# A graph layer on one core: the direction masks are applied after the edges are turned, and the sorted groups are placed earlier

## The chip, the cores and the metric

The kernel runs on one core of one Trainium2 chip. TensorE (PE) multiplies, with its weight loads shown apart as PEld; VectorE (DVE), ScalarE (ACT) and GpSimd (POOL) work element by element; SyncE (SP) starts transfers. POOL here issues the indirect DMAs that scatter. The metric is the time of one execution on the device, in microseconds (us).

## The reference

One layer of a graph network: 12,500 nodes of 64 features, 400,000 edges with a source `row`, a target `col` and 64 features of their own; the edges come sorted by `col`.

```python
h = relu(layernorm(x))
edge_in  = concat([h[col], edge_attr])                 # 128 features an edge
out_mask, in_mask = (row < col), (row > col)
flow_out = segment_sum(mlp2(edge_in, Wo1, bo1, Wo2, bo2) * out_mask, row)
flow_in  = segment_sum(mlp2(edge_in, Wi1, bi1, Wi2, bi2) * in_mask, row)
x = x + mlp2(concat([flow_in, flow_out]), Wn1, bn1, Wn2, bn2)
# mlp2(h) = relu(relu(h @ W1 + b1) @ W2 + b2), 128 hidden, 64 out
```

## The kernel before

`prepare` normalises the nodes, projects them through the node half of both first layers (`proj`, kept in DRAM) and makes, for each group of 512 edges, the keys that the edge phase needs. `row_keys` holds two 16-bit keys for each edge: the row's slot, and the target relative to the group's smallest. It works in 14 steps over the nodes; from step 7 on each step also makes one block of 128 groups' columns.

`edge_phase` walks through 782 positions, one group of 512 edges each, as a software pipeline: every engine has its own loop over the positions, written out by hand, with semaphores between them. The steps of a group are: DVE writes `masked` (line 1101), the 64 features of each edge twice, side by side, once times the in mask and once times the out mask; PE transposes it into PSUM (`ps_t`, line 1244); ACT copies that to `maskedT` (line 1303); PE multiplies by the edge weights and adds the node half, picked from a window of `proj` by a one-hot matrix (lines 1268 and 1271); ACT applies relu (`hidden`, line 1333); PE multiplies by the second layer (line 1258); ACT applies relu (`both`, line 1318) and writes the bias for the next group (line 1322); DVE picks the direction of each edge (line 1124, the message).

Then a group is summed by row in one of two ways. 574 groups are scattered: DVE builds `same` (line 1139), four 128x128 matrices of equal rows; PE adds up equal rows (line 1280); ACT copies the sums to `flow_sb` (line 1340); DVE computes the addresses `slot_u` (line 1183); POOL issues four indirect DMAs of 128 rows (line 1392) that add to four tables in DRAM. `flow_sb` and `slot_u` have seven buffers (`FLOWS`), and they are given free when the DMAs have landed; this is the queue in front of POOL. The other 208 groups are sorted: ACT counts ranks (`signs`, line 1365), DVE makes permutation matrices (`place_of`, line 1175), PE puts the messages in order (line 1231), and they go to DRAM (`stash`). When a batch of such groups is complete, units multiply it into sums that stay in SBUF: DVE makes a one-hot matrix (`hot`, line 1093), PE multiplies (line 1211), DVE takes the sums (lines 1061 to 1069).

`Plan` sets the order. `SPACING` says in every how many positions one is a sorted group, for seven batches (six of 32, one of 16). The units of a batch start seven positions after the batch's last group and are spread evenly until the next batch's, the last one's until four positions before the end. Before, the first batch goes one in 3 positions, the next five one in 3.63, the last one in 5. Counting the plan's own lists: the first units stand at position 101, up to there 34 sorted and 67 scattered groups; from 101 to 681 there are 4.3 units a position; the last batch's units fill positions 759 to 777, 11.4 to each of the 23 positions left.

SP loads ahead, four groups deep: the edges, the keys (spread over all 128 partitions), the window. The window's load waits until the first layer of four groups earlier is done.

`node_phase` then adds the four tables and the kept sums and applies the last MLP.

Of the kernel before, what the change touches and what calls it, by code (L numbers as in the profile page):

```python
# [6 lines left out]
P = 128  # L7
# [4 lines left out]
U16 = mybir.dt.uint16  # L12
I16 = mybir.dt.int16
# [17 lines left out]
SPACING = (3,) + 5 * (3.63,) + (5,)  # L31
# [20 lines left out]
SAMES = 5  # L52
BOTHS = 3
MASKEDS = 3
# [180 lines left out]
def gnn_kernel(nc, x, src, dst, ea, Wo1, bo1, Wo2, bo2, Wi1, bi1, Wi2, bi2, Wn1, bn1, Wn2, bn2, out):  # L235
# [9 lines left out]
    row_keys = dram("row_keys", (sh.blocks * P, 2 * GROUP), U16)  # L245
    order_keys = dram("order_keys", (sh.sorted_blocks * P, GROUP))
# [7 lines left out]
    with ExitStack() as ctx:  # L254
# [29 lines left out]
        with ExitStack() as edges:  # L284
# [6 lines left out]
                    proj, row_keys, order_keys, key_cols, bases, pieces[:-LATE], tables_zeroed, x_sb, sums)  # L291
            edge_phase(nc, sh, plan, keep, ea, proj, row_keys, order_keys, stash, tables, pieces[-LATE:],
# [61 lines left out]
def prepare(nc, sh, keep, x, src, dst, Wo1, bo1, Wo2, bo2, Wi1, bi1, Wi2, bi2, Wn1, bn1, Wn2, bn2,  # L354
            proj, row_keys, order_keys, key_cols, bases, pieces, tables_zeroed, x_sb, sums):
# [14 lines left out]
    with ExitStack() as ctx:  # L370
# [12 lines left out]
        rows_u = dst_i[:].bitcast(U16).rearrange("q b (k e) -> q b k e", k=2)  # L383
        dmin = sb("dmin", [P, NB])
# [14 lines left out]
        b_rest = sums[0:1, 100:103, :].rearrange("p j f -> p (j f)")[:, 0:B_END]  # L399
# [12 lines left out]
        third_row = sums[:, 96:99, :].rearrange("p j f -> p (j f)")[:, 0:P + 1].rearrange("p (m k) -> p m k", k=PARTS)  # L412
# [42 lines left out]
        key_stored = sem("key_stored")  # L455
# [24 lines left out]
        def _(sp):  # L480
# [17 lines left out]
            for s in range(steps):  # L498
# [24 lines left out]
            sp.dma_start(key_cols, key_col[:].rearrange("p g t -> p (g t)")).then_inc(key_stored, 16)  # L523
            sp.wait_ge(key_stored, 16)
# [3 lines left out]
            sp.wait_ge(rows_stored, 16)  # L528
# [46 lines left out]
        def _(act):  # L575
# [55 lines left out]

            def out_column(b):
# [9 lines left out]
            for s in range(steps):  # L642
# [241 lines left out]
def edge_phase(nc, sh, plan, keep, ea, proj, row_keys, order_keys, stash, tables, late_pieces,  # L884
# [6 lines left out]
    with ExitStack() as ctx:  # L891
# [10 lines left out]
        keys_sb = sb("keys_sb", [P, 4, 2, GROUP], U16)  # L902
        window = sb("window", [P, 4, HID], BF16)
        col = sb("col", [P, 4, 2 * TILES])
        masked = sb("masked", [P, MASKEDS, TILES, 2, FEAT])
# [40 lines left out]
        masked_made = sem("masked_made")  # L946
# [50 lines left out]
        def _(sp):  # L997
            for i in range(N):
                r, group = i % 4, plan.group[i]
                e0 = min(group * GROUP, sh.last_e0)  # L1000
                if i >= 4:
                    sp.wait_ge(masked_made, i - 3)
                sp.dma_start(edges_sb[:, r, :, :].rearrange("p t f -> p (t f)"),
                             ea[e0:e0 + GROUP, :].rearrange("(p t) f -> p (t f)", t=TILES)).then_inc(edges_in[r], 16)
                if i >= 4:
                    if plan.scattered[i - 3]:
                        sp.wait_ge(same_made, plan.scattered[i - 3])
                    sp.wait_ge(onehot_made, i - 3)
                if plan.is_sorted[i]:
# [37 lines left out]
        def _(dve):  # L1047
# [59 lines left out]
            mask(0)  # L1107
            for i in range(N + LAG + 1):
                j, e = i - LAG, i - LAG - 1
                r, front = i % 4, plan.at(i)  # L1110
# [16 lines left out]
                if plan.at(i + 1):  # L1127
                    mask(i + 1)
# [800 lines left out]
```

## Time and profile before

| | us |
|---|---|
| median of 3 runs | 4788.72 (4783.89 to 4793.62) |
| the profiled execution, its own time | 4777.44 |
| its span, first to last instruction | 4775.7 |
| busy in the span: PE, DVE, ACT, POOL | 4236.9, 3740.1, 3006.7, 3850.9 |

A busy time is the time in which the engine had an instruction running, whatever it waited for inside it; the shares are 89%, 78%, 63% and 81%. `prepare` takes the first 171 us, the edge phase ends near 4670 us, the node phase takes the rest. The mean granted TensorE clock is 0.973 of full speed.

### The profile page before, as it was taken

Reading aid. Unit: us, or ns where it says so; the run is one execution under the profiler, and the core shown is the slowest. Engines: PE = TensorE matmul, PEld = TensorE weight load, DVE = VectorE, ACT = ScalarE, POOL = GpSimd, SP = SyncE. Lnnn points to the kernel's source line nnn. Section 1 sums busy time; section 2 is a strip of 40 time slices with the busy share of each in tenths; the row PEclk is TensorE's granted clock in tenths of the full one; section 3 lists DMA queues with packets and bytes.
Section 4 is the critical chain, followed back from the end, with each engine's and each line's share of the span. In section 5 each row is a group of like instructions: output and inputs, shape, how many; then the busy total and the mean of one; then the engine's idle time right before and its main releaser. Section 6 shows DMA issues by size and latency. Waiting matters only on the chain. (4 is left out here: it accounts for less than half of the span.)

```text
span 4775.7 us, 118625 instructions
## 1 busy us (share of the span) xinstructions
PE 4236.9 (89%) x35383; PEld 3566.1 (75%) x35383; DVE 3740.1 (78%) x14871; ACT 3006.7 (63%) x6309; POOL 3850.9 (81%) x2349
## 2 busy tenths in 40 slices
PE   5588789999999999999999999999999999999865
PEld 4466568778778777777887778777778878888753
DVE  7566578877787878878778887878878878888965
ACT  4588776666666666666666666666666665555222
POOL 5488888888888888888888888888888888888870
PEclk9899999999999999999999999999999999999987
DMA  8877777666766666766667667667666666666567
GB/s 302 242 140 140 127 136 124 119 117 116 131 121 115 121 115 114 130 122 116 118 114 130 120 116 121 118 108 135 117 111 123 121 123 107 105 110 113 74 130 253
DMA packets 955780, 622.53 MB, mean 130 GB/s; under 512 B 707552, under 2 KB 834789, under 8 KB 952812
## 3 DMA queue, kind: packets, MB, share of 16 engines
q1 hardware_dynamic: 496488, 488.65, 35.6%
q0 software_dynamic: 331296, 79.09, 28.8%
q10 hardware_dynamic: 127370, 47.16, 4.0%
q8 instruction: 307, 5.03, 0.4%
q14 instruction: 319, 2.61, 0.2%
HBM read 441.99 MB, written 172.56 MB: 129 GB/s over the span
## 5 line engine op out<-in xcount | busy, mean ns | idle before, releaser
L1392 POOL DMA_INDIRECT flow<-flow_sb,slot_u x2296 | 3760.0, 1638 | 723.0 <-issue 656.9
L1211 PE MATMUL ps_s<-tile_sb,hot 128*128 128x193 bf16 x14988 | 1517.3, 249 | 248.4 <-DVE hot L1093 187.1
L1211 PEld LDWEIGHTS ps_s<-tile_sb,hot 128*128 128x128 bf16 x14988 | 1282.3, 99 | 423.2 <-DVE hot L1093 355.9
L1093 DVE TENSOR_SCALAR hot<-count,offset 128x768 bf16<-128x768 uint16 (+5 forms) x3278 | 1091.1, 391 | 6.4 <-PE ps_s L1211 0.9
L1258 PE MATMUL ps_z<-w_second,hidden 128*128 128x128 f32 x6256 | 858.3, 281 | 62.6 <-ACT hidden L1333 61.8
L1258 PEld LDWEIGHTS ps_z<-w_second,hidden 128*128 128x128 f32 x6256 | 780.1, 196 | 88.3 <-ACT hidden L1333 87.2
L1268 PE MATMUL ps_h<-maskedT,w_edge 128*128 128x512 f32 x1564 | 825.7, 610 | 0.0
L1303 ACT ACTIVATE maskedT<-ps_t 128x512 f32<-128x512 f32 x782 | 460.1, 588 | 495.8 <-PE ps_t L1244 480.4
L1280 PEld LDWEIGHTS ps_f<-both,same 128*128 128x128 f32 x4592 | 604.8, 192 | 207.6 <-issue 183.2
L1333 ACT ACTIVATE hidden<-ps_h 128x512 f32<-128x512 f32 x782 | 460.9, 589 | 407.9 <-PE ps_h L1271 405.4
L1139 DVE SCALAR_TENSOR_TENSOR same<-keys_sb,col,tri 128x128 f32<-128x128 uint16 x2296 | 667.5, 343 | 0.0
L1365 ACT ACTIVATE signs<-order_sb,order_col 128x512 bf16<-128x512 f32 x832 | 591.5, 714 | 100.5 <-ACT in_order L1350 100.5
L1280 PE MATMUL ps_f<-both,same 128*128 128x64 f32 x4592 | 575.0, 268 | 0.6 <-ACT flow_sb L1340 0.6
L1101 DVE TENSOR_TENSOR masked<-edges_sb,cols 128x512 f32<-128x512 f32 x782 | 531.8, 680 | 9.1 <-DMA edges_sb<-in_edge_attr 8.9
L1124 DVE COPY_PREDICATED both<-cols,both 128x256 f32<-128x256 int16 x782 | 343.6, 439 | 233.5 <-ACT both L1318 232.5
L1318 ACT ACTIVATE both<-ps_z 128x512 f32<-128x512 f32 x782 | 463.0, 592 | 87.4 <-PE ps_z L1258 84.6
L1244 PE MATMUL ps_t<-ident,masked 128*128 128x128 f32 x3128 | 482.7, 278 | 36.2 <-DVE masked L1101 36.2
L1183 DVE TENSOR_SCALAR slot_u<-kept,spare 128x4 uint32<-128x4 f32 x574 | 141.1, 246 | 447.8 <-DMA flow<-flow_sb,slot_u 447.1
L1322 ACT ACTIVATE ps_z<-b_second 128x512 f32<-128x512 f32 x781 | 469.9, 602 | 24.7
L1244 PEld LDWEIGHTS ps_t<-ident,masked 128*128 128x128 f32 x3128 | 354.2, 143 | 57.1 <-DVE masked L1101 43.0
L1350 ACT ACTIVATE in_order<-ps_o 128x390 bf16<-128x390 f32 x416 | 206.9, 497 | 298.6 <-PE ps_o L1231 295.1
L1231 PE MATMUL ps_o<-parts_of,place_of 128*128 128x195 bf16 x3328 | 354.1, 248 | 37.0 <-ACT in_order L1350 35.4
(134 smaller groups left out, 3680.5 us busy)
## 6 DMA issues: line engine op xcount, KB each, us to landing
keys_sb<-row_keys SPq DMA_DIRECT2D x574, 256.0 KB
edges_sb<-in_edge_attr SPq DMA_DIRECT2D x782, 128.0 KB
order_sb<-order_keys SPq DMA_DIRECT2D x208, 256.0 KB
stash<-in_order ACTq DMA_DIRECT2D x208, 196.0 KB
tile_sb<-stash SPq DMA_DIRECT2D x104, 392.0 KB, 4.0
flow<-flow_sb,slot_u POOLq DMA_INDIRECT x2296
keys_sb<-row_keys SPq DMA_DIRECT2D x208, 128.0 KB
parts<-flow SPq DMA_DIRECT2D x56, 448.0 KB, 10.1
```

The lines of the kernel that those rows point to most:

```text
L1093: nc.vector.tensor_scalar(hot[:, u % HOT, needed], keep["count"][:, needed], offset[:, c % 2, at:at + 1], None, ALU.is_equal).then_inc(hot ...
L1101: nc.vector.tensor_tensor(masked[:, n % MASKEDS, :, :, :], edges_sb[:, n % 4, :, :].unsqueeze(2).to_broadcast([P, TILES, 2, FEAT]), cols[: ...
L1139: last = nc.vector.scalar_tensor_tensor(same[:, k % SAMES, t, :], keys_sb[:, r, 0, t * P:(t + 1) * P], col[:, k % 4, t:t + 1], tri[:], ALU ...
L1211: last = nc.tensor.matmul(ps_s[:, q % 3, side * SPAN:(side + 1) * SPAN], hot[:, u % HOT, b * P:(b + 1) * P], tile_sb[:, unit["lot"] % FIN, ...
L1244: last = nc.tensor.transpose(ps_t[:, t * P:(t + 1) * P], masked[:, a % MASKEDS, t, :, :].rearrange("p d f -> p (d f)"), ident[:])
L1258: last = nc.tensor.matmul(ps_z[:, t * P:(t + 1) * P], hidden[:, c % 2, t * P:(t + 1) * P], keep["w_second"][:], start=False, stop=(t == TI ...
L1268: nc.tensor.matmul(ps_h[:], keep["w_edge"][:], maskedT[:, b % 2, :], start=True, stop=False)
L1280: last = nc.tensor.matmul(ps_f[:, t * FEAT:(t + 1) * FEAT], same[:, k % SAMES, t, :], message(d)[:, t, :], start=True, stop=True)
L1318: act.activation(both[:, c % BOTHS, :, :, :].rearrange("p t d f -> p (t d f)"), ps_z[:], ACT.Relu).then_inc(both_made, 1)
L1322: act.activation(ps_z[:].rearrange("p (t n) -> p t n", t=TILES), keep["b_second"][:].unsqueeze(1).to_broadcast([P, TILES, 2 * FEAT]), ACT. ...
L1365: act.activation(signs[:, t % 2, :], order_sb[:, k % 2, :], ACT.Sign, bias=keep["order_col"][:, group, t:t + 1], accum_out=rank[:, k % 2, ...
L1392: pool.indirect_dma_start(out=tables[c], out_offset=bass.IndirectOffsetOnAxis(ap=slot_u[:, k % FLOWS, t:t + 1], axis=0), in_=flow_sb[:, k ...
```

## The change

The direction masks move behind the transposition. In `edge_phase`, ACT now writes `paired` (`pair`), the edge features twice and unmasked; PE transposes that; and DVE multiplies the transposed tile in PSUM by a mask with the edges along the free axis and writes `maskedT` (`choose`). ACT's copy of `ps_t` and DVE's `masked` are gone. The masks come as bytes: `prepare` makes them on ACT (`directions`, two activations for each of seven blocks, in steps 7 to 10), SP stores them to `dir_rows` in DRAM, and the edge phase loads them for each group with two more DMAs, each spread over 64 partitions.

PE's transposition of a group moves in its loop from ahead of the second layer to behind the first layer of the group before. DVE does `choose(i - 1)` first in its iteration i, ahead of the message; ACT does `pair(i + 1)` first in its own.

`SPACING` becomes 2.5 for the first batch and 3.68 for the next five; the last stays at 5. By the plan's own lists the first units then stand at position 85, up to there 34 sorted and 51 scattered groups; from 85 to 673 there are 4.2 to 4.3 units a position; the last batch's units start at 751, 8.5 to each of the 31 positions left.

```diff
-SPACING = (3,) + 5 * (3.63,) + (5,)
+SPACING = (2.5,) + 5 * (3.68,) + (5,)
...
+    dir_rows = dram("dir_rows", (sh.blocks * P, 2 * GROUP), U8)
...
+                    sp.wait_ge(dirs_made, 2 * NB)
+                    sp.dma_start(dir_rows.rearrange("(b q) k -> q b k", q=P),
+                                 dirs.rearrange("q b k e -> q b (k e)")).then_inc(rows_stored, 16)
...
+            def directions(b):
+
+                if b == 0:
+                    act.wait_ge(fields_made, 1)
+                for d, (scale, bias) in enumerate(((-1.0, 1.0), (1.0, 0.0))):
+                    act.activation(dirs[:, b, d, :].rearrange("q (t p) -> q p t", t=TILES),
+                                   out_r[:, b, :].rearrange("q (p t) -> q p t", t=TILES),
+                                   ACT.Copy, scale=scale, bias=bias).then_inc(dirs_made, 1)
...
+                if s >= COLS_FROM:
+                    for b in range(min((s - COLS_FROM) * 2, NB), min((s - COLS_FROM + 1) * 2, NB)):
+                        directions(b)
...
-                    sp.wait_ge(masked_made, i - 3)
+                    sp.wait_ge(paired_made, i - 3)
...
+                    sp.wait_ge(maskedT_made, i - 3)
+                for d in range(2):
+                    sp.dma_start(dir_sb[d * FEAT:(d + 1) * FEAT, r, :],
+                                 dir_rows[group:group + 1, d * GROUP:(d + 1) * GROUP]
+                                 .to_broadcast([FEAT, GROUP])).then_inc(keys_in[r], 16)
...
-            def mask(n):
-                group = plan.group[n]
-                dve.wait_ge(edges_in[n % 4], turns(n))
-                if n >= MASKEDS:
-                    dve.wait_ge(transposed, n - MASKEDS + 1)
-                nc.vector.tensor_tensor(
-                    masked[:, n % MASKEDS, :, :, :],
-                    edges_sb[:, n % 4, :, :].unsqueeze(2).to_broadcast([P, TILES, 2, FEAT]),
-                    cols[:, group, C_MASKS].rearrange("p (t d) -> p t d", d=2).unsqueeze(3)
-                    .to_broadcast([P, TILES, 2, FEAT]), ALU.mult).then_inc(masked_made, 1)
+            def choose(n):
+
+                dve.wait_ge(transposed, n + 1)
+                if n >= 2:
+                    dve.wait_ge(first_done, n - 1)
+                nc.vector.tensor_tensor(maskedT[:, n % 2, :], ps_t[:], dir_sb[:, n % 4, :],
+                                        ALU.mult).then_inc(maskedT_made, 1)
...
+                if plan.at(i - 1):
+                    choose(i - 1)
...
+            def pair(n):
+
+                act.wait_ge(edges_in[n % 4], turns(n))
+                if n >= PAIREDS:
+                    act.wait_ge(transposed, n - PAIREDS + 1)
+                act.activation(paired[:, n % PAIREDS, :, :, :], edges_sb[:, n % 4, :, :].unsqueeze(2)
+                               .to_broadcast([P, TILES, 2, FEAT]), ACT.Copy).then_inc(paired_made, 1)
+
+            pair(0)
...
-                if plan.at(a):
-                    act.wait_ge(transposed, a + 1)
-                    if a >= 2:
-                        act.wait_ge(first_done, a - 1)
-                    act.activation(maskedT[:, a % 2, :], ps_t[:], ACT.Copy).then_inc(maskedT_made, 1)
+                if plan.at(i + 1):
+                    pair(i + 1)
```

## Rows read from the trace of the kernel before

**Rows 1.** The page's costliest group of POOL: busy, mean ns | idle before, releaser.

```profile
L1392 POOL DMA_INDIRECT flow<-flow_sb,slot_u x2296 | 3760.0, 1638 | 723.0 <-issue 656.9
```

**Rows 2.** Waits, whole span: engine, line, waited for: us, times, longest.

```profile
DVE slot_u L1183 <- DMA flow<-flow_sb,slot_u: 447.1, 211, 6.9
POOL flow L1392 <- DMA flow<-flow_sb,slot_u: 40.5, 112, 3.5
POOL flow L1392 <- ACT flow_sb L1340: 13.9, 26, 2.5
```

**Rows 3.** Waits from 700 to 3900 us.

```profile
PE ps_s L1211 <- DVE hot L1093: 164.3, 195, 3.2
```

**Rows 4.** Stages: window, length, busy by engine (instructions), PE clock, DMA share, GB/s.

```profile
207.62:247.49 39.87, 33.37 (x231) 25.53 (x231) 25.90 (x115) 34.32 (x79) 33.47 (x22) 1.00 0.78 140
657.00:3935.00 3278.00, 3054.26 (x26089) 2588.07 (x26088) 2644.85 (x10894) 2179.38 (x4652) 2765.37 (x1683) 0.99 0.68 120
152.00:171.00 19.00, 0.00 (x0) 0.00 (x0) 0.06 (x1) 0.24 (x1) 2.61 (x1) 0.53 0.95 374
```

**Rows 5.** POOL in order of time, its first and last scatter: start, us, idle before.

```profile
196.84 1.77 POOL L1392 DMA_INDIRECT flow<-flow_sb,slot_u  x1 [11.08 <-issue]
...
4667.12 1.55 POOL L1392 DMA_INDIRECT flow<-flow_sb,slot_u  x1 [0.30 <-issue]
```

**Rows 6.** POOL in order of time: scatters that begin beside line 1101.

```profile
198.91 1.72 POOL L1392 DMA_INDIRECT flow<-flow_sb,slot_u  x1 [0.31 <-issue]
...
1541.74 2.00 POOL L1392 DMA_INDIRECT flow<-flow_sb,slot_u  x1 [0.31 <-issue]
...
4612.10 1.74 POOL L1392 DMA_INDIRECT flow<-flow_sb,slot_u  x1 [0.30 <-issue]
```

**Rows 7.** DVE in order of time, the same stretch as the middle of Rows 6.

```profile
1541.30 0.43 DVE L1124 COPY_PREDICATED both<-cols,both 128x256 f32<-128x256 int16 x1
1541.63 0.68 DVE L1101 TENSOR_TENSOR masked<-edges_sb,cols 128x512 f32<-128x512 f32 x1
```

**Rows 8.** POOL in order of time: scatters that begin beside line 1139.

```profile
200.94 1.55 POOL L1392 DMA_INDIRECT flow<-flow_sb,slot_u  x1 [0.30 <-issue]
...
4616.00 1.68 POOL L1392 DMA_INDIRECT flow<-flow_sb,slot_u  x1 [0.30 <-issue]
```

**Rows 9.** Groups by line (the last one from 400 to 4500 us).

```profile
L1101 DVE TENSOR_TENSOR masked<-edges_sb,cols 128x512 f32<-128x512 f32 x782 | 531.8, 680 | 9.1 <-DMA edges_sb<-in_edge_attr 8.9
L1303 ACT ACTIVATE maskedT<-ps_t 128x512 f32<-128x512 f32 x782 | 460.1, 588 | 495.8 <-PE ps_t L1244 480.4
L1322 ACT ACTIVATE ps_z<-b_second 128x512 f32<-128x512 f32 x781 | 469.9, 602 | 24.7
L1061 DVE TENSOR_REDUCE added_up<-ps_s 128x128 f32<-128x384 f32 (+1 forms) x289 | 155.5, 538 | 33.9 <-PE ps_s L1211 33.9
```

**Rows 10.** SP's queue in order of time: loads for sorted groups, one in three positions.

```profile
207.62 0.43 SPq L1016 DMA_DIRECT2D order_sb<-order_keys  x1
...
247.49 0.42 SPq L1016 DMA_DIRECT2D order_sb<-order_keys  x1
```

**Rows 11.** ACT in order of time, steps 8 to 11 of prepare.

```profile
110.78 0.70 ACT L634 ACTIVATE cols<-ps_col 128x512 int16<-128x512 f32 x1
111.35 0.69 ACT L635 ACTIVATE cols<-ps_col 128x512 int16<-128x512 f32 x1
...
114.48 0.91 ACT L609 ACTIVATE hT<-ps_hT 64x896 f32<-64x896 f32 x1 [0.17 <-PE ps_hT L815]
...
134.88 0.60 ACT L629 ACTIVATE key_col<-ps_col 128x512 int16<-128x512 f32 x1 [8.92 <-PE ps_col L830]
```

**Rows 12.** PE in order of time: first layer, then a transposition, one position.

```profile
1541.21 0.38 PE L1271 MATMUL ps_h<-onehot,window 126*128 126x512 bf16 x1
...
1544.64 0.60 PE L1244 MATMUL ps_t<-ident,masked 128*128 128x128 f32 x4
```

More of the change, by code:

```diff
@@ L12 @@
 U16 = mybir.dt.uint16
+U8 = mybir.dt.uint8
 I16 = mybir.dt.int16
@@ L52 @@
 SAMES = 5
+PAIREDS = 2
 BOTHS = 3
-MASKEDS = 3
 FLOWS = 7
@@ L290, in gnn_kernel @@
             prepare(nc, sh, keep, x, src, dst, Wo1, bo1, Wo2, bo2, Wi1, bi1, Wi2, bi2, Wn1, bn1, Wn2, bn2,
-                    proj, row_keys, order_keys, key_cols, bases, pieces[:-LATE], tables_zeroed, x_sb, sums)
-            edge_phase(nc, sh, plan, keep, ea, proj, row_keys, order_keys, stash, tables, pieces[-LATE:],
+                    proj, row_keys, dir_rows, order_keys, key_cols, bases, pieces[:-LATE], tables_zeroed, x_sb, sums)
+            edge_phase(nc, sh, plan, keep, ea, proj, row_keys, dir_rows, order_keys, stash, tables, pieces[-LATE:],
                        tables_zeroed, late_zeroed, x, x_sb, x_again, sums, sums_back, sorted_in, sorted_out)
@@ L354, in prepare @@
 def prepare(nc, sh, keep, x, src, dst, Wo1, bo1, Wo2, bo2, Wi1, bi1, Wi2, bi2, Wn1, bn1, Wn2, bn2,
-            proj, row_keys, order_keys, key_cols, bases, pieces, tables_zeroed, x_sb, sums):
+            proj, row_keys, dir_rows, order_keys, key_cols, bases, pieces, tables_zeroed, x_sb, sums):
     cols, ident, tri, pid, spare = (keep[k] for k in ("cols", "ident", "tri", "pid", "spare"))
@@ L383, in prepare @@
         rows_u = dst_i[:].bitcast(U16).rearrange("q b (k e) -> q b k e", k=2)
+        dirs_from = sums.shape[1] - 2 * NB * GROUP // (4 * FEAT)
+        dirs = sums[:, dirs_from:, :].rearrange("p j f -> p (j f)").bitcast(U8).rearrange(
+            "p (b k e) -> p b k e", k=2, e=GROUP)
+        assert dirs_from >= 82 + SORTED * TILES // FEAT
         dmin = sb("dmin", [P, NB])
@@ L398, in prepare @@
         b_row = sb("b_row", [1, B_END])
-        b_rest = sums[0:1, 100:103, :].rearrange("p j f -> p (j f)")[:, 0:B_END]
+        b_rest = sums[0:1, 60:63, :].rearrange("p j f -> p (j f)")[:, 0:B_END]
         b_parts = sb("b_parts", [1, 3, B_END], BF16)
@@ L411, in prepare @@
         proj_rest = sums[:, 0:56, :].rearrange("p j f -> p (j f)").rearrange("p (r m h) -> p r m h", r=2, h=HID)
-        third_row = sums[:, 96:99, :].rearrange("p j f -> p (j f)")[:, 0:P + 1].rearrange("p (m k) -> p m k", k=PARTS)
+        third_row = sums[:, 56:59, :].rearrange("p j f -> p (j f)")[:, 0:P + 1].rearrange("p (m k) -> p m k", k=PARTS)
         key_col = sb("key_col", [P, sh.groups, TILES], I16)
@@ L454, in prepare @@
         key_copied = sem("key_copied")
[L455 removed]
+        dirs_made = sem("dirs_made")
         flag_tr = sem("flag_tr")
@@ L881, in run_steps, with edge_phase @@
         step(turns, s)
-def edge_phase(nc, sh, plan, keep, ea, proj, row_keys, order_keys, stash, tables, late_pieces,
+def edge_phase(nc, sh, plan, keep, ea, proj, row_keys, dir_rows, order_keys, stash, tables, late_pieces,
                tables_zeroed, late_zeroed, x, x_sb, x_again, sums, sums_back, sorted_in, sorted_out):
@@ L1126, in _ @@
                         both[:, j % BOTHS, :, 0, :]).then_inc(message_made, 1)
-                if plan.at(i + 1):
-                    mask(i + 1)
                 if front:
-                    dve.wait_ge(keys_in[r], turns(i))
+                    dve.wait_ge(keys_in[r], 3 * turns(i))
                     if plan.scatters(i):
@@ L1238, in _ @@
                 units, behind = (plan.at_position[n] if plan.at(n) else [] for n in (i, i - 1))
-                if plan.at(a):
-                    pe.wait_ge(masked_made, a + 1)
-                    if a >= 1:
-                        pe.wait_ge(maskedT_made, a)
-                    for t in range(TILES):
-                        last = nc.tensor.transpose(
-                            ps_t[:, t * P:(t + 1) * P],
-                            masked[:, a % MASKEDS, t, :, :].rearrange("p d f -> p (d f)"), ident[:])
-                    last.then_inc(transposed, 1)
                 if plan.at(c):
@@ L1272, in _ @@
                                      start=False, stop=True).then_inc(first_done, 1)
+                if plan.at(a):
+                    pe.wait_ge(paired_made, a + 1)
+                    if a >= 1:
+                        pe.wait_ge(maskedT_made, a)
+                    for t in range(TILES):
+                        last = nc.tensor.transpose(
+                            ps_t[:, t * P:(t + 1) * P],
+                            paired[:, a % PAIREDS, t, :, :].rearrange("p d f -> p (d f)"), ident[:])
+                    last.then_inc(transposed, 1)
                 if plan.scatters(d):
```

12 lines of the change are left out of this document (5 added, 7 removed).

## The prediction

> **What bounds the kernel now.** I read POOL first, because the table of busy times leaves it in doubt: PE is busy for 89% of the span and POOL for 81%. POOL's group [rows 1] has 2296 scatters of 1.638 us and, ahead of them, 723.0 us of idle time, 656.9 of it "issue", time in which nothing was waited for: 0.31 us a scatter. From the start of the first scatter to the end of the last there are 4668.7 - 196.8 = 4471.8 us [rows 5]; 2296 x (1.638 + 0.31) = 4473. So POOL runs from end to end without a hole that matters. The waits [rows 2] say the same from the other side: it waited for ACT's `flow_sb` for 13.9 us in all, its 112 waits for a landing are 0.36 us each, which is the usual gap, and DVE stood for 447.1 us at `slot_u` until a buffer came back from POOL. The seven buffers are full nearly all the time.
>
> PE is next. From 657 to 3935 us the order goes from position 101 to 681, 580 positions of 5.65 us; PE is busy for 3054 of 3278 us, 5.27 a position [rows 4]. Most of its idle time is a wait for `hot`, 164.3 us [rows 3], behind a DVE that stands at `slot_u`. PE could go at some 5.3 us; POOL sets 5.65.
>
> The kernel gets faster, then, only if a scatter gets shorter, or if POOL starts earlier; it gets slower if POOL runs empty.
>
> **What makes a scatter long.** With DVE quiet at the end, one takes 1.55 us [rows 5]. Next I laid POOL's and DVE's order of time over each other. 419 scatters begin while line 1101 runs, or up to 0.35 us ahead of it; they take 1.815 us on average, the other 1877 take 1.597 (the first and the last of the 419 stand in [rows 6]). In the one in between, at 1541.74, the mask multiply had begun 0.11 us before [rows 7]: 2.00 us. Together that is 419 x (1.815 - 1.597) = 91 us. It isn't true of every instruction there: 363 scatters that begin inside `same`, with no mask multiply near, take 1.584 us [rows 8].
>
> The Trainium skill has a rule for this ("SBUF — State Buffer", section "Who interferes with whom"): a VectorE instruction with two inputs in SBUF contends with a GpSimd instruction that reads SBUF, and one with at most one input there, outside the two-port modes, does not. The slow scatters beside line 1101 agree; `same`, which also reads two tiles of SBUF, does not agree. By the rule `choose`, with one input in PSUM, would be free, and the sum would keep the whole 91 us.
>
> **The change part by part.** The terms are set against the profiled execution's own 4777.4 us.
>
> *The mask multiply goes:* 91 us at most. The message copy of line 1124 stands just ahead of it and stays, and some of these scatters begin inside it [rows 7]; I leave 6 us to it and take -85. `choose` itself isn't in the trace. If it holds a scatter as line 1101 does, the term is 0; if a scatter came down to 1.55 everywhere, it is 2296 x 0.088 = -200. `choose` reads one tile of SBUF less than line 1101, and the nearest instruction that reads PSUM, line 1061, is no longer for it: 538 ns for 384 elements against 680 for 512 [rows 9]. So I take 680 ns for `choose`: DVE's work stays as it is.
>
> *ACT:* `pair` for the copy to `maskedT`. The copy takes 588 ns, and 602 is what a 512-column copy out of SBUF takes at line 1322 [rows 9]: +0.01 us a position, hidden, ACT being busy for 2179 of 3278 us [rows 4]. Without that cover it would be 11 us.
>
> *The new wait:* DVE's iteration now begins with `choose`, and stands until PE has transposed the group before. Queued behind it are the message (PE's scatter sums and ACT's `part` copies wait for that), `same`, and at the end `hot`, for which PE waits. In the position shown the first layer ends at 1541.59 [rows 12]; the transposition, 0.60 us, would follow there, and `choose` after it, so that the message starts near 1542.9 and not at 1541.30 [rows 7]. 1.6 us late, of which 0.6 come back because no mask multiply follows: 1.0. But `hot` of this iteration is wanted by PE only behind its next transposition and scatter sum, a period later, and DVE works for 2645/580 = 4.56 us of 5.65. I cost it at 0. The cover is about 1 us a position; without it, 0.5 us a position over 580 is 290 us.
>
> *Loads:* two more DMAs a position on SP, 128 rows of 512 bytes, queued ahead of the keys and the window. SP runs four groups ahead, so they are hidden. The DMA engines are at 0.68 in this stage, and at 0.78 near 230 us [rows 4], where a scatter follows its predecessor just as closely. 0.
>
> *The first batch:* between the loads of [rows 10] lie three sorted groups, nine positions, in 39.87 us: 13.29 for two scattered and one sorted group, while the queue fills. ACT is busy for 34.3 us of it [rows 4]; the rest are waits in the sorted part. A scattered position costs ACT four activations of 512 columns and one of 256, at 0.59 to 0.60 for the long ones [rows 9], with starts some 0.1 us inside the one before [rows 11]: I estimate 2.4. A sorted one then has 8.5, and at one in 2.5 there are 1.5 x 2.4 + 8.5 = 12.1 us for 1.5 groups, 8.07 a group. POOL takes 7.5: its 39.87 - 33.47 = 6.4 us of gaps, at 0.30 each, are 21.3 scatters, 1.87 us from one to the next. It runs empty for 0.57 us a group, 48 groups: +27 (at the least 10, if ACT closes its waits; at the most 45).
>
> *After that* the queue starts empty, and POOL needs 2.68 x 4 x (1.638 - 0.037 + 0.31)/3.68 = 5.57 us a position, PE 5.3: it fills again. +5 for holes until then.
>
> *The start:* 14 activations in `prepare`. Two neighbours of that shape start 0.57 us apart, and ACT has only 0.17 us between steps [rows 11]; steps 7 to 9 get four each, 2.3 us, about 6 in all; the last two hide in ACT's wait of 8.92. The store of 0.9 MB adds some 2.4 us at 374 GB/s [rows 4], and the first positions wait for two more loads, some 3: +11 (3 to 15).
>
> *The end:* the last batch's units are thinner, so the 13.9 us of waits for ACT go [rows 2], 6 of which are above the usual 0.31, and the front, ahead again there, keeps POOL's buffers full to the last group: I take -10 (0 to -12).
>
> Sum: 4777.4 - 85 + 27 + 5 + 11 - 10 = 4725. The median of the runs is 11.3 above the profiled execution, so 4737.
>
> **Rivals.** *No relief:* `choose` holds POOL as the mask multiply did. For it: nothing in the trace has one input in PSUM and a large one in SBUF while POOL runs; and what separates line 1101 from `same` isn't known. Against it: line 1061 and `same` don't hold scatters. Then 4737 + 85 = 4822, slower.
>
> *The new wait decides:* DVE and PE step in each other's rhythm, and upstream needs more than POOL's 5.57 us. The point is 0.27 us lost a position over PE's 5.3; at 0.5 it is 0.23 x 588 = 135 us: 4870. Against it: the slack above.
>
> *More relief:* holds of other instructions chain onto line 1101 and go too, 150 us: 4672.
>
> *Half relief, or a first batch that starves POOL for twice as long:* near 4785, no change.
>
> **How the numbers follow.** Forecast 0.60 (4737, own range 4700 to 4778); more relief 0.10; no change 0.10; no relief 0.13; the wait 0.07. A measurement tells 0.2% from no change, here 4779 to 4798. Faster: the forecast but for 0.02, and more relief: 0.68. Same 0.11. Slower 0.21. The range from 4670 to 4822 leaves out the wait and the outer halves of the two outermost others.
>
> **What would show it.** POOL's mean should fall from 1.638 to about 1.60, with no scatter of 2 us beside `choose`; waits of POOL for `flow_sb` should appear before 600 us, some 30 us in all, and vanish from the end; the first scatter should begin near 208 us; `choose` should last about 680 ns. A mean of 1.638 means no relief. Long waits of PE for `maskedT` or `hot` together with holes in POOL after 1000 us mean that the new wait decides.

## The result, and the profile after

The changed kernel takes 4772.94 us (median of 9 runs, 4764.90 to 4779.03), the kernel before 4791.10 (9 runs, 4780.79 to 4797.98). The ratio is 0.9965, with a 95% interval from 0.9956 to 0.9973: 18 us faster, a third of the 52 us forecast. The profiled execution took 4770.77 us, its span is 4768.6. It lies 2.2 us below its median, the one of before 13.7 below the median of these 9 runs; so between the two traces only 6.7 of the 18 us are seen, and the ledger below is made between the traces.

The costliest groups of the page after: POOL's scatters, the new multiply of DVE and the new copy of ACT (busy, mean ns | idle before, releaser).

```profile
L1421 POOL DMA_INDIRECT flow<-flow_sb,slot_u x2296 | 3695.6, 1610 | 753.7 <-issue 638.9
...
L1127 DVE TENSOR_TENSOR maskedT<-ps_t,dir_sb 128x512 f32<-128x512 f32 x782 | 534.0, 683 | 354.8 <-PE ps_t L1291 344.2
...
L1325 ACT ACTIVATE paired<-edges_sb 128x512 f32<-128x512 f32 x782 | 485.5, 621 | 38.0 <-DMA edges_sb<-in_edge_attr 21.3
```

Against [rows 1] POOL's busy time fell by 64.4 us, and its idle time rose by 30.7. `choose` lasts 683 ns, as line 1101 did [rows 9].

POOL in order of time, after: the first scatter, the first and the last that begin beside `choose`, the very last (start, us, idle before).

```profile
222.55 1.65 POOL L1421 DMA_INDIRECT flow<-flow_sb,slot_u  x1 [11.00 <-issue]
...
237.10 1.55 POOL L1421 DMA_INDIRECT flow<-flow_sb,slot_u  x1 [0.30 <-issue]
...
4587.42 1.55 POOL L1421 DMA_INDIRECT flow<-flow_sb,slot_u  x1 [2.00 <-DMA flow<-flow_sb,slot_u]
...
4659.26 1.55 POOL L1421 DMA_INDIRECT flow<-flow_sb,slot_u  x1 [0.30 <-issue]
```

The first scatter begins 25.7 us later than in [rows 5], and the last ends 7.9 us earlier: -64.4 + 30.7 + 25.7 = -8.0. Behind the last scatter nothing changed (107.0 us to the end of the span before, 107.8 after). So all of it is in POOL's queue, in three terms: shorter scatters, more idle time between them, a later start.

The scatter at 237.10 has `choose` beside it, in DVE's order of time:

```profile
236.83 0.68 DVE L1127 TENSOR_TENSOR maskedT<-ps_t,dir_sb 128x512 f32<-128x512 f32 x1
```

It takes 1.55 us; the one beside line 1101 at 1541.74 took 2.00 [rows 6, 7].

The message copy (line 1124 before, 1148 after) now runs behind `choose`. A scatter that begins beside it, POOL's line first, then DVE's:

```profile
1773.35 1.72 POOL L1421 DMA_INDIRECT flow<-flow_sb,slot_u  x1 [0.30 <-issue]
```

```profile
1773.22 0.44 DVE L1148 COPY_PREDICATED both<-cols,both 128x256 f32<-128x256 int16 x1
```

Waits after, whole span (us, times, longest).

```profile
DVE maskedT L1127 <- PE ps_t L1291: 344.2, 243, 3.7
...
DVE slot_u L1205 <- DMA flow<-flow_sb,slot_u: 296.5, 159, 10.8
...
POOL flow L1421 <- ACT flow_sb L1369: 56.7, 70, 2.4
...
POOL flow L1421 <- DMA flow<-flow_sb,slot_u: 43.5, 117, 3.2
```

Waits after, from 190 to 700 us, and then from 4400 to 4670 us.

```profile
POOL flow L1421 <- ACT flow_sb L1369: 45.8, 34, 2.4
```

```profile
POOL flow L1421 <- ACT flow_sb L1369: 0.6, 2, 0.3
```

POOL's waits for `flow_sb` have moved to the first batch. Here and below a hole is idle time ahead of a scatter above the usual gap of about 0.30 us, the first scatter's left out: 12.4 us before and 42.8 after, 35.1 of them ahead of 700 us, 6.9 behind 4500, and 0.8 between 700 and 4400. DVE now stands at two places, at `choose` for PE and at `slot_u` for POOL, and PE waits less for it. Waits after, 700 to 3900 us, to be held against [rows 3]:

```profile
PE ps_s L1233 <- DVE hot L1119: 104.0, 128, 2.3
```

The late start is in `prepare`. ACT in order of time, after (start, us, elements of one, count); the trace calls the buffer of the directions `sums`:

```profile
101.32 9.45 ACT L645 ACTIVATE sums<-out_r 128x512 uint8<-128x512 f32 x4
...
116.18 9.43 ACT L645 ACTIVATE sums<-out_r 128x512 uint8<-128x512 f32 x4
...
131.01 9.45 ACT L645 ACTIVATE sums<-out_r 128x512 uint8<-128x512 f32 x4
...
145.86 4.89 ACT L645 ACTIVATE sums<-out_r 128x512 uint8<-128x512 f32 x2
```

Four `directions` activations take 9.45 us, 2.36 each, where 0.57 had been assumed. A step lasts 116.18 - 101.32 = 14.9 us; before, one of these steps lasted 6.1 (from one `hT` to the next, 108.38 to 114.48). POOL, which waits for ACT's `proj_parts` in each step, shows it from the other side:

```profile
113.17 3.59 POOL L575 TENSOR_TENSOR proj_parts<-sums,proj_parts 128x1792 bf16<-128x1792 f32 x1 [14.23 <-ACT proj_parts L632]
128.01 3.59 POOL L575 TENSOR_TENSOR proj_parts<-sums,proj_parts 128x1792 bf16<-128x1792 f32 x1 [11.25 <-ACT proj_parts L632]
```

### The profile page after: what moved, and what is told of

Same layout as the page of the kernel before. It is cut to its first block and busy times, and to the rows that moved or that the text cites. A ratio compares the mean times of both kernels' runs of the same rounds, so it can differ in the third digit from the quotient of the medians.

```text
span 4768.6 us, 120190 instructions
## 1 busy us (share of the span) xinstructions
PE 4233.5 (89%) x35383; PEld 3556.9 (75%) x35383; DVE 3736.4 (78%) x14871; ACT 3026.4 (63%) x6323; POOL 3786.0 (79%) x2349
## 5 line engine op out<-in xcount | busy, mean ns | idle before, releaser
L1421 POOL DMA_INDIRECT flow<-flow_sb,slot_u x2296 | 3695.6, 1610 | 753.7 <-issue 638.9
L1271 PEld LDWEIGHTS ps_z<-w_second,hidden 128*128 128x128 f32 x6256 | 767.6, 193 | 128.3 <-ACT hidden L1362 126.1
L1281 PE MATMUL ps_h<-maskedT,w_edge 128*128 128x512 f32 x1564 | 834.5, 616 | 17.5 <-DVE maskedT L1127 16.8
L1127 DVE TENSOR_TENSOR maskedT<-ps_t,dir_sb 128x512 f32<-128x512 f32 x782 | 534.0, 683 | 354.8 <-PE ps_t L1291 344.2
L1291 PEld LDWEIGHTS ps_t<-ident,paired 128*128 128x128 f32 x3128 | 396.3, 142 | 352.0 <-issue 244.6
L1302 PEld LDWEIGHTS ps_f<-both,same 128*128 128x128 f32 x4592 | 559.4, 192 | 8.6 <-DVE both L1148 8.2
L1325 ACT ACTIVATE paired<-edges_sb 128x512 f32<-128x512 f32 x782 | 485.5, 621 | 38.0 <-DMA edges_sb<-in_edge_attr 21.3
L1291 PE MATMUL ps_t<-ident,paired 128*128 128x128 f32 x3128 | 473.2, 273 | 27.4 <-ACT paired L1325 27.4
L1369 ACT ACTIVATE flow_sb<-ps_f 128x256 f32<-128x256 f32 x574 | 218.9, 381 | 272.4 <-PE ps_f L1302 173.1
L1205 DVE TENSOR_SCALAR slot_u<-kept,spare 128x4 uint32<-128x4 f32 x574 | 142.1, 248 | 297.3 <-DMA flow<-flow_sb,slot_u 296.5
```

The source lines that it names most:

```text
L1127: nc.vector.tensor_tensor(maskedT[:, n % 2, :], ps_t[:], dir_sb[:, n % 4, :], ALU.mult).then_inc(maskedT_made, 1)
L1271: last = nc.tensor.matmul(ps_z[:, t * P:(t + 1) * P], hidden[:, c % 2, t * P:(t + 1) * P], keep["w_second"][:], start=False, stop=(t == TI ...
L1281: nc.tensor.matmul(ps_h[:], keep["w_edge"][:], maskedT[:, b % 2, :], start=True, stop=False)
L1291: last = nc.tensor.transpose(ps_t[:, t * P:(t + 1) * P], paired[:, a % PAIREDS, t, :, :].rearrange("p d f -> p (d f)"), ident[:])
L1302: last = nc.tensor.matmul(ps_f[:, t * FEAT:(t + 1) * FEAT], same[:, k % SAMES, t, :], message(d)[:, t, :], start=True, stop=True)
L1325: act.activation(paired[:, n % PAIREDS, :, :, :], edges_sb[:, n % 4, :, :].unsqueeze(2) .to_broadcast([P, TILES, 2, FEAT]), ACT.Copy).then ...
```

## The experiments

All ratios are to the kernel before, timed beside each run (medians of before 4794.30, 4791.90 and 4791.92 us in the three groups of runs; 4791.10 beside the change). Each trace is of one execution: in the eight kernels with `choose` out of PSUM the mean of a scatter lies between 1609 and 1613 ns, which is 10 us over 2296 scatters, so smaller differences between traces are not read. The ledger of the traces, times in us where nothing else is said:

| kernel | ratio (95%) | median | first scatter | mean of a scatter, ns | holes (ahead of 700 us) | last scatter ends |
|---|---|---|---|---|---|---|
| before | 1 | 4791.10 | 196.8 | 1638 | 12.4 (0) | 4668.7 |
| the change | 0.9965 (0.9956 to 0.9973) | 4772.94 | 222.6 | 1610 | 42.8 (35.1) | 4660.8 |
| directions written in rows | 0.9939 (0.9926 to 0.9951) | 4766.22 | 210.3 | 1613 | 42.8 (35.2) | 4656.9 |
| the change with the old spacing | 0.9917 (0.9904 to 0.9931) | 4754.40 | 223.2 | 1612 | 27.0 (0) | 4651.2 |
| before with the new spacing | 1.0003 (0.9993 to 1.0013) | 4797.44 | 194.3 | 1644 | 14.2 (8.2) | 4681.9 |
| turned edges copied to SBUF | 1.0101 (1.0086 to 1.0115) | 4841.90 | 211.5 | 1626 | 82.8 (68) | 4728.1 |
| directions spread | 0.9901 (0.9887 to 0.9916) | 4748.18 | 201.8 | 1610 | 40.7 (34.2) | 4638.0 |
| spread, spacing 3 / 3.63 / 4.4 | 0.9854 (0.9837 to 0.9870) | 4722.83 | 199.6 | 1610 | 16.3 (0) | 4611.4 |
| transposition later | 0.9885 (0.9868 to 0.9902) | 4740.53 | 210.0 | 1610 | 27.0 (18.4) | 4633.0 |
| spread, spacing 2.75 / 3.65 / 4.6 | 0.9835 (0.9820 to 0.9850) | 4713.86 | 201.3 | 1609 | 10.5 (4.2) | 4605.8 |
| that, and the transposition later | 0.9831 (0.9816 to 0.9847) | 4714.15 | 201.0 | 1610 | 10.6 (1.4) | 4608.7 |
| before, spacing 2.75 / 3.65 / 4.6 | 0.9966 (0.9952 to 0.9979) | 4776.13 | 194.3 | 1641 | 6.9 (0.2) | 4668.0 |

**1. The directions written along the row.** `directions` writes single bytes 128 bytes apart, because it reads its input along the row and turns the order in the output. Here the input is read with the stride, and the bytes are written one behind the other.

```diff
-                    act.activation(dirs[:, b, d, :].rearrange("q (t p) -> q p t", t=TILES),
-                                   out_r[:, b, :].rearrange("q (p t) -> q p t", t=TILES),
+                    act.activation(dirs[:, b, d, :].rearrange("q (t p) -> q t p", t=TILES),
+                                   out_r[:, b, :].rearrange("q (p t) -> q t p", t=TILES),
```

> The changed kernel with one edit: the two activations that make the direction bytes write along the row and read with a stride, instead of reading along the row and writing single bytes 128 bytes apart. Theory (the strided byte writes, 2.36 us each on ScalarE, push the first scatter from 196.8 to 222.6 us): an activation falls to 0.6 to 1.2 us, the first scatter starts near 205 us, the span ends 14 to 20 us earlier than in the changed kernel, near 4755 us. Rival (the store of the masks and the loads that are queued ahead of the first groups make the delay): first scatter still at 218 us or later, time within 5 us of the changed kernel's 4773.

ACT in order of time, and POOL's first scatter, in this kernel:

```profile
101.07 4.30 ACT L645 ACTIVATE sums<-out_r 128x512 uint8<-128x512 f32 x4
...
110.82 4.29 ACT L645 ACTIVATE sums<-out_r 128x512 uint8<-128x512 f32 x4
```

```profile
210.34 1.65 POOL L1421 DMA_INDIRECT flow<-flow_sb,slot_u  x1 [11.05 <-issue]
```

An activation takes 1.07 us instead of 2.36, a step 9.8 instead of 14.9, and the first scatter comes 12.2 us earlier, where some 18 had been expected. The ratio falls by 0.0026, 12 us. Between the traces the last scatter ends only 3.9 us earlier, as the scatters add up to 8.6 us more in this one, which is within the spread named above. Half of the late start was the order of the bytes; what is left of it, 210.3 - 196.8 = 13.5, is the subject of experiment 5.

**2. The change with the old spacing.**

```diff
-SPACING = (2.5,) + 5 * (3.68,) + (5,)
+SPACING = (3,) + 5 * (3.63,) + (5,)
```

> The changed kernel with the spacing of before (3 and 3.63). Theory (GpSimd sets the pace; the first batch at one in 2.5 starves it for 35 us and nothing gives that back): the holes before 700 us go, mean scatter stays near 1.61, time 25 to 35 us under the changed kernel, near 4742. Rival (the wider spacing of the later batches is needed, since with shorter scatters PE and VectorE would be late): holes after 1000 us of 30 us or more, time at or over the changed kernel's 4773.

POOL's waits from 190 to 700 us, and then from 4400 to 4670 us:

```profile
POOL flow L1421 <- ACT flow_sb L1369: 0.6, 2, 0.3
```

```profile
POOL flow L1421 <- ACT flow_sb L1369: 21.7, 8, 4.4
```

No hole is left in the first batch, but 25.9 us of holes stand behind 4500 us, where before had 12.4 in all: the likely reason, not tried alone, is that with shorter scatters POOL empties its queue sooner while the last batch's units hold up the rest. The ratio is 0.0048 lower than the change's, 23 us, just short of the 25 to 35 expected. So by the ratios the spacing loses 23 us in the changed kernel, and the masks with their late start gain 40. The traces show the sign and less of the size: the last scatter ends 9.6 us earlier than in the change (holes down by 15.8, scatters 5.9 longer in sum) and 17.5 earlier than in the kernel before.

**3. The new spacing alone**, in the kernel before.

```diff
-SPACING = (3,) + 5 * (3.63,) + (5,)
+SPACING = (2.5,) + 5 * (3.68,) + (5,)
```

> The kernel before with the new spacing alone (2.5 and 3.68). Theory: the scatters stay at 1.63 to 1.64 us, holes of 20 to 40 us appear before 700 us, those at the end go: 15 to 30 us slower than before, near 4812. Rival (the spacing is what made the changed kernel faster): 10 to 20 us faster than before, and the same 1.64.

POOL's waits from 190 to 700 us:

```profile
POOL flow L1392 <- ACT flow_sb L1340: 13.8, 18, 0.9
```

No difference can be measured (1.0003); 15 to 30 us slower had been expected, with 20 to 40 us of holes. The same first batch costs 8.2 us of holes in this pipeline and 35.1 in the changed one.

Part of that difference is POOL itself: a shorter scatter empties the queue sooner. The first 204 scatters (51 groups) last 400.6 us from the start of the first to the end of the last in this kernel and 417.4 in the changed one. The holes among them grow by 26.0 us (7.8 to 33.8), and the scatters get shorter by 9.2 in sum (1.622 to 1.577 us each): so about 9 us of the holes are time that shorter scatters could not turn into speed, and 16.8 us are a slower supply.

ACT's work for a position is nearly the same in both (`paired` takes 621 ns, the copy to `maskedT` took 588 [rows 9]), and ACT isn't full in either: in 300 us of the first batch it has something running for 257.3 us here and 253.2 in the changed kernel. Most of its waiting is for PE's ordering. ACT's group of `in_order` in the changed kernel, from 250 to 550 us:

```profile
L1379 ACT ACTIVATE in_order<-ps_o 128x390 bf16<-128x390 f32 x48 | 23.9, 498 | 31.3 <-PE ps_o L1253 31.3
```

That is 0.65 us for each; from 220 to 520 us of this kernel it is 23.7 us for 52, 0.46 each. So the slower supply comes with the new order; experiment 7 tries one part of it.

**4. The turned edges copied to SBUF first.** Made from experiment 1. ACT copies `ps_t` to a tile in SBUF, and `choose` reads that: its two inputs are in SBUF again, as those of line 1101 were. (One of the eleven `hot` buffers makes room, and PE's next transposition waits for the copy instead of the multiply.)

```diff
+                if plan.at(a):
+                    act.wait_ge(transposed, a + 1)
+                    if a >= 1:
+                        act.wait_ge(maskedT_made, a)
+                    act.activation(turned[:], ps_t[:], ACT.Copy).then_inc(turned_made, 1)
...
-                dve.wait_ge(transposed, n + 1)
+                dve.wait_ge(turned_made, n + 1)
...
-                nc.vector.tensor_tensor(maskedT[:, n % 2, :], ps_t[:], dir_sb[:, n % 4, :],
+                nc.vector.tensor_tensor(maskedT[:, n % 2, :], turned[:], dir_sb[:, n % 4, :],
```

> As the first of these runs, but ScalarE copies the turned tile from PSUM to SBUF and VectorE multiplies it there, so that its multiply again has two inputs in SBUF; everything else as it was (one buffer less for the one-hot matrices, to make room). Theory (two large inputs in SBUF are what holds a scatter): scatters that begin inside the multiply go from 1.56 back to about 1.85 us, the mean from 1.61 to 1.63 to 1.65. Rival (the hold came from the broadcast or the 16-bit mask of the old multiply): scatters beside it stay at 1.56 to 1.60, the mean at 1.61. The time can be longer for ScalarE's added 0.59 us a position and is not what is read here.

The groups of POOL's scatters and of `choose` in this kernel:

```profile
L1427 POOL DMA_INDIRECT flow<-flow_sb,slot_u x2296 | 3733.9, 1626 | 794.2 <-issue 650.1
```

```profile
L1128 DVE TENSOR_TENSOR maskedT<-turned,dir_sb 128x512 f32<-128x512 f32 x782 | 538.6, 689 | 826.7 <-ACT turned L1368 800.7 <-issue 23.2 <-DVE found L1093 0.5
```

Against experiment 1 this costs 78 us (0.0162), 69.4 between the traces. Of these 29.7 us are longer scatters and 40.8 idle time of POOL; the copy sits in the chain ahead of `choose`, where DVE waits 800.7 us for it, and 68 of the 82.8 us of holes lie ahead of 700 us. The first part is the test. Scatters that begin while the multiply runs take 1.774 us (297 of them); in the changed kernel 1.558 (270), in the kernel before 1.836 (282). The place in DVE's loop, the length and the output are those of `choose`; where the input lies is different, and ACT's copy ahead of it is new. Most of the hold comes back with the second input in SBUF: 0.216 of 0.278 us. About 1.85 had been expected beside the multiply; the rest of the hold is not explained (line 1101 also read a broadcast input and a 16-bit mask).

**5. The directions moved to where ACT waits**, made from experiment 1: one block in each of steps 5 and 6, two in step 7, three in step 10, ahead of `key_column`. The first block waits for `order_made` instead of `fields_made`.

```diff
+                for b in {5: (0,), 6: (1,), 7: (2, 3), 10: (4, 5, 6)}.get(s, ()):
+                    directions(b)
...
-                if s >= COLS_FROM:
-                    for b in range(min((s - COLS_FROM) * 2, NB), min((s - COLS_FROM + 1) * 2, NB)):
-                        directions(b)
```

> The changed kernel with the byte activations along the row (1.07 us each, as the run before measured) and placed where ScalarE stood idle in the kernel before: one block in steps 5 and 6, two in step 7 and three in step 10, each ahead of the copy that waits for PE. Theory (what is left of the late start is these activations in ScalarE's way): first scatter between 200 and 204 us against 210.3 in the first run and 222.6 in the changed kernel, time 5 to 10 us under the first run's 4766. Rival (the rest of the delay is the loads and the store of the masks): first scatter stays at 208 us or later, same time.

ACT in order of time:

```profile
92.79 2.15 ACT L645 ACTIVATE sums<-out_r 128x512 uint8<-128x512 f32 x2
...
98.82 4.12 ACT L645 ACTIVATE sums<-out_r 128x512 uint8<-128x512 f32 x4
...
122.38 6.29 ACT L645 ACTIVATE sums<-out_r 128x512 uint8<-128x512 f32 x6
```

The first scatter begins at 201.8, and the kernel is at 0.9901, 0.0038 (18 us) below experiment 1, where 5 to 10 had been expected; between the traces 8.5 us are the earlier start, and 8.6 are shorter scatters, within the spread named above. Of the 25.7 us of late start 20.7 were ACT in `prepare`. The 5.0 that are left stand for the store, the first loads and the new order of the first positions together; no run splits them.

**6. The old first batch with a thinner last one**, on experiment 5.

```diff
-SPACING = (2.5,) + 5 * (3.68,) + (5,)
+SPACING = (3,) + 5 * (3.63,) + (4.4,)
```

> The same with the spacing 3, 3.63 and 4.4: the first batch as before, but the last batch's groups closer, so that its units start at position 750 (759 before, 751 in the change) and are as thin as in the change, 8.2 a position. Theory (with GpSimd setting the pace, time is the first scatter's start, the scatters' own 4412 us or so, and the holes; 3 avoids the first holes, the thin end avoids the last ones): no holes before 700 us, under 10 us of holes after 4400, time near 4738. Rival (the 7.5 units a position from 681 to 750 make PE the bound and open holes there): 20 us of holes between 3900 and 4500 us, time near 4755.

0.9854, 4722.83 us, where 4738 had been expected: the holes ahead of 700 us are gone again, and of the 25.9 us behind 4500 in experiment 2 there are 8.1 left. Another 8.2 are new, nearly all between 4260 and 4370 us (the longest gap 3.19 us, POOL waiting for ACT), where the sixth batch's units are thicker; the rival had 20 there.

**7. The transposition later on PE**, on experiment 1, with the change's spacing: behind the scatter sums and the first half of the ordering of the sorted group.

```diff
-                if plan.at(a):
-                    pe.wait_ge(paired_made, a + 1)
...
                 if plan.sorts(e):
                     put_in_order(e, 0)
+                if plan.at(a):
+                    pe.wait_ge(paired_made, a + 1)
...
```

> The first run's kernel with PE's transposition moved once more, behind the scatter sums and the first half of the ordering. The spacing alone, on the kernel before, had only 8 us of holes in the first batch, the changed kernel 35. Theory (the transposition ahead of the ordering, and VectorE's mask multiply ahead of the message, lengthen the chain of a sorted group there by some 0.5 us): holes before 700 us fall to 15 to 25 us, time 8 to 15 us under the first run's 4766. Rival (the holes come from ScalarE's own work): 30 to 40 us of holes as before. A third possibility is that the later transposition makes VectorE late in the main stretch: holes after 1000 us, slower.

POOL's waits from 190 to 700 us, then DVE's at `slot_u` over the whole span:

```profile
POOL flow L1421 <- ACT flow_sb L1369: 23.9, 18, 1.9
```

```profile
DVE slot_u L1205 <- DMA flow<-flow_sb,slot_u: 84.5, 60, 10.7
```

The holes of the first batch fall from 35.2 to 18.4 us, and the ratio from 0.9939 to 0.9885, 26 us, where 8 to 15 had been expected (23.9 between the traces, 7.9 of it shorter scatters). The first 204 scatters last 403.0 us instead of 417.1 in experiment 1. That is within 2.4 us of experiment 3, and ACT waits for PE's ordering as there (23.7 us for 52 `in_order` from 240 to 540 us). So nearly all of the slower supply is the place of the transposition, ahead of the sums and the ordering. Of the 9.8 us of holes in these 204 scatters that are left above experiment 3, 7.3 are the shorter scatters (1.622 to 1.586 us). DVE stands less at `slot_u` (84.5 us, 296.5 in the change) and longer at `choose`; from 700 to 4400 us that goes with 3.8 us of holes.

**8. A first batch between the two**, on experiment 5.

```diff
-SPACING = (2.5,) + 5 * (3.68,) + (5,)
+SPACING = (2.75,) + 5 * (3.65,) + (4.6,)
```

> As the second of these runs with the spacing 2.75, 3.65 and 4.6: units from position 93, the last batch's from 748 at 7.7 a position. By the theory of the holes: 5 to 15 us of them before 700 us, under 8 us at the end, time 4735 to 4748, that is within 8 us of the second run. Rival (an earlier start of the units relieves PE all along and is worth more than the holes): 10 us or more under the second run.

POOL's group, then its first and last scatter:

```profile
L1420 POOL DMA_INDIRECT flow<-flow_sb,slot_u x2296 | 3694.5, 1609 | 721.5 <-issue 651.3
```

```profile
201.27 1.65 POOL L1420 DMA_INDIRECT flow<-flow_sb,slot_u  x1 [11.57 <-issue]
...
4604.22 1.55 POOL L1420 DMA_INDIRECT flow<-flow_sb,slot_u  x1 [0.30 <-issue]
```

4713.86 us, 0.9835, where 4735 to 4748 had been expected: the best version here together with the next, 1.65% faster than the kernel before, though its interval overlaps that of experiment 6. The first batch at one in 2.75 instead of 2.5 has 4.2 us of holes there instead of 34.2, a steep fall between the two.

**9. All of it**, experiment 8 with the order of experiment 7 (the two diffs above).

> All that helped together: byte activations along the row and in idle places, spacing 2.75, 3.65 and 4.6, PE's transposition behind the scatter sums and the first half of the ordering. Theory (the time is the first scatter's start, 201 us, the scatters' own 3693 us with 0.31 us between them, the holes and the 109 us behind): only the last 10 us of holes are left to gain, time 4705 to 4714. Rival (the later transposition eats the lead that VectorE has in the main stretch, as the small waits at slot_u in the run with it hint): holes of 10 us or more after 700 us, time over 4718.

0.9831 (0.9816 to 0.9847), not to be told from experiment 8. With the holes nearly gone by the spacing (4.2 us ahead of 700), the later transposition has little left to give.

**10. That spacing on the kernel before.**

```diff
-SPACING = (3,) + 5 * (3.63,) + (5,)
+SPACING = (2.75,) + 5 * (3.65,) + (4.6,)
```

> The kernel before with the spacing 2.75, 3.65 and 4.6 alone. Theory (with the long scatters GpSimd is the bound by more, and only its holes, 12 us at the end, can be won): scatters of 1.64 us, 5 to 12 us faster than before, near 4783. Rival (this spacing makes most of the gain of the best run): 4760 or less.

POOL's group:

```profile
L1392 POOL DMA_INDIRECT flow<-flow_sb,slot_u x2296 | 3767.3, 1641 | 713.5 <-issue 656.6
```

0.9966, 16 us, a little more than the 5 to 12 expected. So at this spacing the masks behind the transposition, with a cheap start, are worth 0.9835/0.9966 = 0.9869, 62 us in the medians; between the two traces the last scatter ends 62.2 us earlier: 72.8 from shorter scatters, less 7.0 of later start and 3.5 of gaps.

## Why the prediction was wrong, step by step

The sign held, and so did the main mechanism: POOL's queue sets the time, and a mask multiply with one input in PSUM does not hold a scatter. Two terms of the sum failed. The relief was put at -85 and measured -64: the message copy, to which 6 us were left, keeps holding scatters, and the scatters beside `hot` and `same`, taken as unchanged, got longer. The start was put at +11 and measured +25.7: the price of an activation was borrowed from one that writes 16-bit integers, where the new one writes single bytes 128 bytes apart. With the smaller misses below (first batch +8, the holes after it -4, the end +4.5) the gain between the traces falls short by 46 us, of which these five make 44, and in the medians it is a third of the forecast. The time lies nearer to the rival of half relief or more starving (4785) than to the forecast, but by other sizes than that rival had: three quarters of the relief, and 35 us of starving where 27 were priced.

*What bounds the kernel:* held. In all twelve kernels the span ends 106.6 to 109.2 us behind the last scatter, and the three terms of POOL's queue add up to the difference (-8.0 against -7.9).

*The mask multiply goes, -85:* measured -64.4. Of the 135 scatters beside the multiply that took 1.9 us or more none is left; the longest beside `choose` takes 1.81. But the 91 us were counted with too wide a net. Sorted by what DVE runs 0.08 us after a scatter begins, 115 of the scatters counted as beside line 1101 begin in the message copy that stood just ahead of it; and now that the message stands behind `choose`, 120 such scatters are among the "others". Sorted that way for the whole span, the 64.4 us are these (count and mean in us, change of the time above the 1.56 that a scatter takes beside an idle DVE):

| DVE runs | before | after | us |
|---|---|---|---|
| the mask multiply | 268 at 1.855 | 249 at 1.560 | -79.1 |
| the message copy | 129 at 1.776 | 122 at 1.726 | -7.6 |
| `hot` | 528 at 1.638 | 502 at 1.662 | +9.7 |
| `same` | 285 at 1.586 | 318 at 1.608 | +7.8 |
| all else, idle too | 1086 | 1105 | +4.8 |

So the multiply's own hold went in full, more than the step had for it, as those scatters came down to 1.560 and not to 1.597. The message's hold stayed: by the step's own measure 122 x (1.726 - 1.597) = 16 us, where it left 6. And the step's silent half, that all the other scatters would stay as they were, failed: without the multiply and the message the others gave back 22 us. The others are as long in every kernel of the same kind (counted as in the prediction, 1.597 to 1.601 us in the three with line 1101, 1.616 to 1.622 in the eight with `choose` out of PSUM), so it is no accident of one trace, though the message's change of place is a part of it. In experiment 4, with the same loads and the same order as experiment 1, the scatters beside `hot` are back at 1.637 (488) from 1.675 (503): the longer `hot` scatters go with the multiply's hold being gone, and not with the new loads. Why, no run settles. Over the three kernels and the eight, the mean of a scatter is 1641 and 1610.5 ns, so the relief is some 70 us; pairs with equal spacing give 58.5, 72.8 and 78.3.

The Trainium skill ("SBUF — State Buffer", section "Who interferes with whom") says that a VectorE instruction with at most one input in SBUF, outside the two-port modes, doesn't contend with GpSimd, and that one with two contends with GpSimd's reads. `choose` agrees (1.560 us beside it, 1.561 beside an idle DVE), and experiment 4 agrees (1.774). `same` hardly does: it has two inputs in SBUF, and the scatters in it take 1.586 to 1.608; there the measurement decides. The same section says that `tensor_scalar` can enter the two-port modes, and so contend, when its operands meet the conditions for them; the scatters in `hot`, at 1.638 to 1.662, agree with that in sign, but it was not tried alone.

*ACT, 0:* held as far as the runs show. `paired` takes 621 ns for 588, and ACT is busy for 63% of the span before and after.

*The new wait, 0:* held after the first batch, not in it. DVE stands for 344.2 us at `choose`, and POOL has 0.8 us of holes between 700 and 4400. PE's waits for `hot` fell from 164.3 [rows 3] to 104.0, where the rival had them rise.

*The loads, 0:* held. 52 MB more, and POOL waits no longer for landings than before (43.5 us in 117 waits, 0.37 each).

*The first batch, +27, and +5 after it:* measured 35.1 and 0.8. The size is near, but by luck in part. The supply was priced at 8.07 us a group and POOL at 7.5, and the changed kernel shows 417.4/51 = 8.18 and 4 x (1.577 + 0.305) = 7.53. But the price was worked out from ACT's time and waits in the old order, as if the new order cost nothing; the kernel before at the same spacing then should have shown the same supply, and it shows 400.6/51 = 7.85 (experiment 3). The place of the transposition makes 14 us of the difference (experiment 7). That is the wait that had been costed at 0: it costs nothing only where the queue is full.

*The start, +11:* measured 25.7, the worst step by its factor. It took the duration of an activation from a neighbour with as many elements (0.57 us, 16-bit integers out of PSUM [rows 11]), although the new one writes bytes 128 bytes apart: 2.36 us. At 14 activations the error is 14 x 1.79 = 25 us of ACT, in steps where ACT had 0.17 us to spare; 20.7 of the late start were ACT in `prepare` (experiment 5), so the rest fell into ACT's waits. For the other part of the step, 5.4 for the store and the first loads, 5.0 us are left over; that they are these is not shown.

*The end, -10:* the waits there fell as forecast (0.6 us from 4400 to 4670), the holes from 12.4 only to 6.9: -5.5. Experiment 2 shows that it is needed: with the old spacing they grow to 25.9.

*The forecast's reserve:* 4737 was 4725 and 11.3 us by which the profiled execution of before lay under its median; after, it lies only 2.2 under its own, so the gain misses the forecast by less in the medians (18 us for 52) than between the traces (6.7 for 52).

## What to carry to other kernels

When a long instruction holds another engine's queue, the relief from removing it is not the sum over the work that began near it: price each neighbour's own hold by itself, leave that in, and allow for the rest getting longer. For a new instruction take a price from a row with the same element size and stride, not only the same count, above all where its engine has no idle time. A queue that hides a new wait hides it only where it is full, and a faster consumer empties it sooner; a change of order and a change of spacing that empties the queue have to be costed together.

## What the runs showed of the hardware

- One activation of 128x512 that writes bytes 128 bytes apart takes 2.36 us; writing them one behind the other and reading with the stride, 1.07; 16-bit output of the same count at L635 takes 0.69 [rows 11].
- Beside a DVE multiply of 128x512 with one input in PSUM and one in SBUF (683 ns) a scatter's issue on POOL takes 1.56 us, as beside an idle DVE; beside one with both in SBUF (689 ns) it takes 1.77.
- Beside DVE's predicated copy of 128x256 out of SBUF (439 ns at line 1124) a scatter's issue takes 1.78 us in the kernel before and 1.73 in the changed one; beside the four `same` instructions of 128x128, which also read two tiles of SBUF, 1.59 to 1.61.
